# Reordering VectorE's adds and ScalarE's exponentials in the routing stage of a one-core decoder kernel

## The chip, the cores and the metric

The kernel runs on one core of a Trainium2 chip. The metric is the device time of one launch in microseconds (us); lower is better. All engine times below come from one profiled execution, whose own time stands in the table.

## What is computed

A decoder layer on x of 16 x 128 x 256 with post-norms: self-attention, a retention-like cross-attention, and a mixture of experts with a shared expert. The change lies in the routing of the mixture and in the shared expert beside it. Cut to that, with T = 2048 tokens:

```
scores = softmax(x @ gate_weight.T)                   # T x 64
topk_w, topk_idx = top_k(scores, 6)
w_dense = zeros(T, 64).at[tokens, topk_idx].add(topk_w)   # "kept" in the kernel
flat = w_dense[:, inv_mapping]                        # T x 8 x 8
scalar = flat.sum(-1)
soft = softmax(where(flat == 0, -1e9, flat), axis=-1)
sh = silu(x @ sh_gate_W.T) * (x @ sh_up_W.T) @ sh_down_W.T
y = einsum(experts(x, soft), scalar) + sh
```

## The kernel before

The program has three blocks one after another: self-attention, `cross_and_route`, and `experts`. The second half of `cross_and_route` is the stage of the change, about 472 to 554 us of the span. It works on four chunks (c = 0 to 3) of 512 tokens, each as four tiles of 128 tokens. The shared expert has 352 features, padded to three blocks (k = 0 to 2), so there are twelve units u = 3c + k; `shared(c, k)` is unit u.

Nothing plans the order: each engine has its instructions written out by hand in one queue, and runs them strictly in that order. Semaphores hold an instruction until its data is there. Matrix products in high precision are three TensorE matmuls (high x high, high x low, low x high; `product`, L45 to L50), so each operand is stored as a high part (a rounded copy, made by ScalarE) and a low part (what is left, a subtraction by VectorE or GpSimd).

For one chunk, the work goes through the engines like this:

- TensorE `logits(c)` (L993) multiplies tokens with the gate. VectorE `largest1(c)` (L1415, L1417) subtracts the maximum. ScalarE `exp1(c)` (L1207) takes the exponential. VectorE `choose(c)` (L1422 to L1439) divides by the sum, finds the six largest of 64 and leaves `kept`.
- TensorE `turn_kept(c)` (L1048) transposes it, ScalarE `take_kept(c)` (L1217) copies it to SBUF, TensorE `flat(c)` (L1060) applies the mapping.
- ScalarE `exp2(c)` (L1213) takes the second exponential from PSUM. VectorE `largest2(c)` (L1445, L1447) and `soften(c)` (L1453 to L1461) make the second softmax, `soft2`. L1455 is a tensor_scalar on 32 columns, L1461 a product of two SBUF operands.
- TensorE `soft_out(c)` (L1040) transposes it into PSUM. For c = 0 and 1 it writes the bank `y_bank[1]`, in which the second half of the shared expert's output lies, so it waits for `share_added` to reach 2(c + 1) (L1038): both `add_shared(c, 0)` and `add_shared(c, 1)` (L1403) must have taken the output out first. For c = 2 it waits for no add.
- ScalarE `soft_high(c)` (L1223, L1226) copies the transposed softmax out in six instructions, VectorE `split_soft(c)` (L1409) makes the low part, SyncE stores it to DRAM.
- Beside it, for each unit: TensorE `shared_in(c, k)`, 12 matmuls of 512 columns; ScalarE `silu_of(u)` (L1192); VectorE `shared(c, k)` (L1397), the product `inner`; ScalarE `high_inner(u)` (L1199), its high part; GpSimd `low_inner(u)` (L817), its low part. On ScalarE, `shared(c, k)` is `silu_of` followed by `high_inner`. TensorE `shared_out(c)`, 36 matmuls of 256 columns, needs the low parts of all three units of the chunk.

TensorE's order from chunk 0 on is: logits(1), shared_in(1,0), turn_kept(0), shared_in(1,1), flat(0), shared_out(0), logits(2), soft_out(0), shared_in(1,2), turn_kept(1), shared_in(2,0), flat(1), shared_out(1), logits(3), soft_out(1), shared_in(2,1), turn_kept(2), shared_in(2,2), flat(2), shared_in(3,0), soft_out(2), shared_in(3,1), turn_kept(3), shared_in(3,2), flat(3), shared_out(2), soft_out(3), shared_out(3).

GpSimd runs `low_inner(u)` in order of units. Between them it does `whole_x2(c)` (L593, a sum over 128x1024) after units 1 and 2, and pieces of the first expert's weights (`first_expert`, L820 to L845) after units 2 to 9: products (L622, L625), casts (L831, L832) and, after units 5 to 8, a subtraction over 128x576 (L836).

Of the kernel before, what the change touches and what calls it, by code (L numbers as in the profile page):

```python
# [27 lines left out]
SI = 3  # L28
# [620 lines left out]
def cross_and_route(nc, a, r, stats, ident, W, ctxT0, held, xT, xT32, Wroute, softT, share_of, soft_dram, stage, scale,  # L649
# [8 lines left out]
    with m.ctx:  # L658
# [453 lines left out]
        def _(act):  # L1112
# [74 lines left out]
            def silu_of(u):  # L1187

                act.wait_ge(up_ready, u + 1)
                if u >= 2:  # L1190
                    act.wait_ge(inner_ready, u - 1)
                act.activation(silu[u % 2], gate_bank[u % 2][:, :], ACT.Silu).then_inc(silu_ready, 1)  # L1192

            def high_inner(u):
                c, k = u // SI, u % SI
                act.wait_ge(inner_ready, u + 1)
                if c >= 2:
                    act.wait_ge(share_y, 2 * (c - 1))
                act.activation(innerT[c % 2][k].hi[:, :], inner[u % 2][:, :], ACT.Copy).then_inc(inner_hi, 1)  # L1199

            def shared(c, k):
                silu_of(c * SI + k)
                high_inner(c * SI + k)

            def exp1(c):
                act.wait_ge(less1_ready, c + 1)
                act.activation(e1[:, :], e1[:, :], ACT.Exp).then_inc(exp1_ready, 1)  # L1207

            def exp2(c):
                act.wait_ge(flat_ready, c + 1)  # L1210
                if c:
                    act.wait_ge(soft2_ready, c)
                act.activation(e2[:, :], token_bank[:, flat_at:flat_at + TT * FK], ACT.Exp).then_inc(exp2_ready, 1)  # L1213

            def take_kept(c):
                act.wait_ge(kept_turned, c + 1)
                act.activation(keptT[:, :], turned_bank[0:E, :], ACT.Copy).then_inc(keptT_ready, 1)  # L1217

            def soft_high(c):
                act.wait_ge(soft_turned, c + 1)  # L1220
                for n in range(GROUPS):
                    for at in (0, 2 * GR):
                        ins = act.activation(softT[n][at:at + GR, c * CT:(c + 1) * CT], soft_of(c, n), ACT.Copy)  # L1223
                    if c:
                        act.wait_ge(soft_stored, 16 * GROUPS * c)
                    act.activation(softT32[:, n * CT:(n + 1) * CT], soft_of(c, n), ACT.Copy).then_inc(softT32_ready, 1)  # L1226
# [6 lines left out]
            normalise_x2(CHUNKS)  # L1233
            silu_of(0)
            silu_of(1)
            high_inner(0)
            for i in range(2):
                high_x2(2 * (CHUNKS - 1) + i)
            high_inner(1)
            exp1(0)  # L1240
            shared(0, 2)
            shared(1, 0)
            take_kept(0)
            shared(1, 1)
            exp2(0)
            exp1(1)
            soft_high(0)
            shared(1, 2)
            take_kept(1)
            shared(2, 0)  # L1250
            exp2(1)
            exp1(2)
            soft_high(1)
            shared(2, 1)
            take_kept(2)
            shared(2, 2)
            exp2(2)
            exp1(3)
            shared(3, 0)
            soft_high(2)  # L1260
            shared(3, 1)
# [6 lines left out]
        def _(dve):  # L1268
# [130 lines left out]
            def add_shared(c, i):  # L1399
                t = c * TT + 2 * i  # L1400
                dve.wait_ge(share_y, 2 * c + i + 1)
                two = r[:, t * D:(t + 2) * D]
                dve.tensor_tensor(two, y_bank[i][:, :], two, ALU.add).then_inc(share_added, 1)  # L1403
# [8 lines left out]
            def largest1(c):  # L1412
                n = c + 1
                dve.wait_ge(logit_ready, n)
                dve.tensor_reduce(top1[:, :], tok3, AX.X, ALU.max).then_inc(top1_ready, 1)  # L1415
                dve.wait_ge(top1_ready, n)
                dve.tensor_tensor(e13, tok3, wide(top1, TT, E), ALU.subtract).then_inc(less1_ready, 1)  # L1417

            def choose(c):
                n = c + 1  # L1420
                dve.wait_ge(exp1_ready, n)
                dve.tensor_reduce(mass[:, :], e13, AX.X, ALU.add).then_inc(mass1_ready, 1)  # L1422
                dve.wait_ge(mass1_ready, n)
                dve.reciprocal(part[:, :], mass[:, :]).then_inc(part1_ready, 1)
                dve.wait_ge(part1_ready, n)
                dve.tensor_tensor(s3[:, :, 0:E], e13, wide(part, TT, E), ALU.mult).then_inc(soft1_ready, 1)

                dve.wait_ge(soft1_ready, n)
                for t in range(TT):  # L1430
                    ins = dve.max(top8[:, t * 8:(t + 1) * 8], soft1[:, t * EX:(t + 1) * EX])
                ins.then_inc(top8_ready, 1)
                dve.wait_ge(top8_ready, n)
                for t in range(TT):
                    ins = dve.match_replace(rest[:, t * EX:(t + 1) * EX], top8[:, t * 8:(t + 1) * 8],
                                            soft1[:, t * EX:(t + 1) * EX], 0.0)
                ins.then_inc(rest_ready, 1)
                dve.wait_ge(rest_ready, n)
                dve.tensor_tensor(kept[:, :].rearrange("p (t e) -> p t e", t=TT), s3[:, :, 0:E], rest3[:, :, 0:E],  # L1439
                                  ALU.subtract).then_inc(kept_ready, 1)  # L1440
# [9 lines left out]
            def soften(c):  # L1450
                n = c + 1
                dve.wait_ge(masked_ready2, n)
                dve.tensor_reduce(mass2[:, :], e2_8, AX.X, ALU.add).then_inc(mass2_ready, 1)  # L1453
                dve.wait_ge(mass2_ready, n)
                dve.tensor_scalar(mass2[:, :], mass2[:, :], 0.5, None, ALU.max).then_inc(guard_ready, 1)  # L1455
                dve.wait_ge(guard_ready, n)
                dve.reciprocal(part2[:, :], mass2[:, :]).then_inc(part2_ready, 1)
                dve.wait_ge(part2_ready, n)
                if c:
                    dve.wait_ge(soft_turned, c)  # L1460
                dve.tensor_tensor(soft2[:, :].rearrange("p (t k) -> p t k", k=F), e2_8, wide(part2, TT * F, F), ALU.mult  # L1461
                                  ).then_inc(soft2_ready, 1)
# [17 lines left out]
            largest2(0)  # L1480
            soften(0)
            add_shared(0, 0)
            choose(1)
            add_shared(0, 1)
            largest1(2)
            split_soft(0)
            shared(1, 2)
# [1 line left out]
            largest2(1)  # L1489
            soften(1)  # L1490
            add_shared(1, 0)
            choose(2)
            add_shared(1, 1)
            largest1(3)
            split_soft(1)
            shared(2, 1)
# [625 lines left out]
```

## Time and profile before

| | us |
|---|---|
| median of 3 runs | 936.45 (934.12 to 937.34) |
| the profiled execution's own time | 934.76 |
| its span, first to last instruction | 933.1 |
| TensorE matmul busy over the span | 877.2 (94%) |
| VectorE, ScalarE, GpSimd busy | 626.1, 538.2, 353.1 |
| stretch 470 to 554 us: TensorE busy | 69.88 of 84 |
| mean granted TensorE clock, whole span / 470 to 554 | 0.983 / 0.90 |

The span is the time between the first and the last instruction on the core; the own time is 1.7 us longer. Busy times overlap between engines. The granted clock is the share of TensorE's full clock (2.4 GHz) that it had; 0.50 is the lower level (1.2 GHz).

### The profile page before, as it was taken

How to read it: one execution, taken by the hardware profiler on the slowest of the kernel's cores; microseconds unless marked ns; L12 is line 12 of the kernel's file. 1: busy time of each engine (PE TensorE's matmuls, PEld its weight loads, DVE VectorE, ACT ScalarE, POOL GpSimd, SP SyncE). 2: the span in 40 equal slices, each digit the busy share in tenths (PEclk: the TensorE clock that was granted, in tenths of full speed). 3: DMA queues.
4: the chain of work that ended last, by engine and by line, in shares of the span. 5: the costliest groups of instructions: out<-in, count | busy, mean ns of one | idle time of the engine just before them, and what ended most of it. 6: DMA issues, size and time to landing. Idle time of an engine off the chain costs nothing. (4 is left out here: it accounts for less than half of the span.)

```text
span 933.1 us, 15873 instructions
## 1 busy us (share of the span) xinstructions
PE 877.2 (94%) x5624; PEld 788.5 (85%) x5624; DVE 626.1 (67%) x1312; ACT 538.2 (58%) x1268; POOL 353.1 (38%) x258
## 2 busy tenths in 40 slices
PE   6899999999999999798998789999999999999993
PEld 6899999999999999687877677888888888888883
DVE  5656565646564646565765546888887887888886
ACT  5655555555565646325564646666656565666554
POOL 2722222222222212030154315574757575757431
PEclk9999999999999999999998799999999999999997
DMA  6300000000000000230000030212112020200002
GB/s 231 111 2 23 1 22 0 22 0 22 0 22 0 11 0 13 65 129 1 1 1 6 8 103 28 89 28 83 61 51 87 29 92 24 87 23 23 24 1 90
DMA packets 16828, 37.71 MB, mean 40 GB/s; under 512 B 2576, under 2 KB 7312, under 8 KB 15632
## 3 DMA queue, kind: packets, MB, share of 16 engines
q1 hardware_dynamic: 16144, 35.03, 10.9%
q0 software_dynamic: 640, 2.10, 0.7%
q8 instruction: 27, 0.44, 0.2%
q14 instruction: 17, 0.14, 0.0%
HBM read 34.50 MB, written 2.62 MB: 40 GB/s over the span
## 5 line engine op out<-in xcount | busy, mean ns | idle before, releaser
L242 POOL TENSOR_TENSOR att_probs<-att_probs,att_share 128x512 f32<-128x512 f32 x64 | 66.4, 1039 | 193.6 <-DVE att_share L528 193.6
L432 ACT ACTIVATE att_probs<-att_score,att_bias 128x128 f32<-128x128 f32 x256 | 90.7, 381 | 41.4 <-DVE att_bias L519 41.2
L1648 POOL TENSOR_TENSOR all_xT_lo<-moe_inner,all_xT_lo 128x512 fp32r<-128x512 f32 x64 | 82.5, 1290 | 83.2 <-ACT all_xT_lo L1834 80.6
L1640 POOL TENSOR_TENSOR all_xT_hi<-moe_xe,all_xT_hi 128x1024 fp32r<-128x1024 f32 x31 | 74.4, 2401 | 63.4 <-ACT all_xT_hi L1788 62.6
L565 DVE SCALAR_TENSOR_TENSOR att_OT_lo<-att_mix,att_bv,att_OT_hi 128x512 fp32r<-128x512 f32 x64 | 45.8, 750 | 58.1 <-ACT att_OT_hi L470 58.1
L1834 ACT ACTIVATE all_xT_lo<-moe_inner 128x512 fp32r<-128x512 f32 x64 | 40.3, 629 | 76.1 <-DVE moe_inner L1905 76.1
L470 ACT ACTIVATE att_OT_hi<-att_mix,att_bv 128x512 fp32r<-128x512 f32 x64 | 43.6, 704 | 66.1 <-PE att_mix L50 66.1
L48 PE MATMUL att_proj<-att_xT_hi,att_Wq_hi 128*128 128x256 f32 x256 | 74.9, 293 | 0.5
L48 PE MATMUL att_acc<-att_Wo_hi,att_OT_hi 128*128 128x256 f32 x256 | 73.0, 285 | 1.6 <-DVE att_OT_lo L565 1.6
L50 PE MATMUL att_proj<-att_xT_hi,att_Wq_lo 128*128 128x256 f32 x256 | 72.2, 282 | 0.0
L49 PE MATMUL att_proj<-att_xT_lo,att_Wq_hi 128*128 128x256 f32 x256 | 72.1, 282 | 0.0
L49 PE MATMUL att_acc<-att_Wo_lo,att_OT_hi 128*128 128x256 f32 x256 | 72.0, 281 | 0.0
L50 PE MATMUL att_acc<-att_Wo_hi,att_OT_lo 128*128 128x256 f32 x256 | 72.0, 281 | 0.0
L303 PEld LDWEIGHTS att_score<-att_KT,att_QT 128*128 128x128 f32 x512 | 62.4, 196 | 10.8 <-issue 6.4
L303 PE MATMUL att_score<-att_KT,att_QT 128*128 128x128 f32 x512 | 64.7, 281 | 6.0 <-DVE att_QT L509 3.8
L1905 DVE TENSOR_TENSOR moe_inner<-moe_gu,moe_silu 128x512 f32<-128x512 f32 x64 | 44.0, 688 | 27.0 <-PE moe_gu L1713 12.1
L448 ACT ACTIVATE att_PT_hi<-att_mix 128x512 fp32r<-128x512 f32 x64 | 37.8, 625 | 34.2 <-PE att_mix L361 34.2
L432 ACT ACTIVATION_READ_ACCUMULATOR att_probs<-att_score,att_bias 128x1 f32 x256 | 56.1, 219 | 0.0
L1867 DVE TENSOR_TENSOR moe_xe<-moe_xe,all_xT 128x512 f32<-128x512 f32 x64 | 44.3, 692 | 17.5 <-PE moe_xe L1687 16.5
L1915 DVE SCALAR_TENSOR_TENSOR all_r<-moe_y,moe_shares,all_r 128x256 f32<-128x256 f32 x128 | 52.8, 475 | 0.0
L1828 ACT ACTIVATE moe_silu<-moe_gu 128x512 f32<-128x512 f32 x64 | 37.9, 592 | 24.0 <-PE moe_gu L50 21.2
L48 PEld LDWEIGHTS att_proj<-att_xT_hi,att_Wq_hi 128*128 128x128 f32 x256 | 48.5, 190 | 2.0 <-ACT att_KT L422 2.0
(287 smaller groups left out, 2856.8 us busy)
## 6 DMA issues: line engine op xcount, KB each, us to landing
all_stage<-in_expert_w SPq DMA_DIRECT2D x8, 1152.0 KB, 5.1
moe_spread<-soft_dram SPq DMA_DIRECT2D x64, 128.0 KB
all_scale<-in_expert_scale SPq DMA_DIRECT2D x8, 320.0 KB, 5.5
att_xT<-in_xT SPq DMA_DIRECT2D x8, 256.0 KB, 3.1
att_stage<-in_Wq SPq DMA_DIRECT2D x4, 512.0 KB, 5.1
att_stage<-in_Wo SPq DMA_DIRECT2D x4, 512.0 KB, 4.6
att_x_tok<-in_x_tok POOLq DMA_DIRECT2D x8, 256.0 KB, 3.1
out<-all_r SPq DMA_DIRECT2D x4, 512.0 KB, 3.0
```

Of the source, the lines that this page charges most:

```text
L48: pe.matmul(out, left.hi, right.hi, start=first, stop=False, **more)
L49: pe.matmul(out, left.hi, right.lo, start=False, stop=False, **more)
L50: return pe.matmul(out, left.lo, right.hi, start=False, stop=last, **more)
L242: pool.tensor_tensor(p3, p3, each, ALU.mult).then_inc(prob_ready, 1)
L303: mm = pe.matmul(score[b][:, h * S:(h + 1) * S], QT[j % 2][:, h * TOK + b * S:h * TOK + (b + 1) * S], KT[:, j % KV * TOK + b * S:j % KV * ...
L432: ins = act.activation(p_[:, c], score[b][:, c], ACT.Exp, bias=bias[b][:, h:h + 1], scale=SCALE, accum_out=m_[:, h:h + 1])
L565: dve.scalar_tensor_tensor(o4(OT.lo), mix[b][:, :].rearrange("p (h q) -> p h q", h=G), bv[:, j:j + 1], o4(OT.hi).bitcast(F32), ALU.add, AL ...
L1640: pool.tensor_tensor(xe[u % 2].lo[:, :], xe32[:, :], xe[u % 2].hi[:, :].bitcast(F32), ALU.subtract).then_inc(xe_lo, 1)
L1648: pool.tensor_tensor(innerT[u % 2].lo[at], inner[at], innerT[u % 2].hi[at].bitcast(F32), ALU.subtract).then_inc(inner_lo, 1)
L1867: dve.tensor_tensor(xe32[:, k * CT:(k + 1) * CT], xe_bank[:, :], xT32[:, k * B * S + c * CT:k * B * S + (c + 1) * CT], ALU.add).then_inc(x ...
L1905: dve.tensor_tensor(inner[rows, cols], up, silu[rows, cols], ALU.mult).then_inc(inner_ready, 1)
L1915: dve.scalar_tensor_tensor(here, y_bank[t // 2][:, t % 2 * D:(t % 2 + 1) * D], shares[:, e * B + at:e * B + at + 1], here, ALU.mult, ALU.a ...
```

## The change

Two edits in written-out orders; no instruction is added or removed.

- VectorE: for chunks 0 and 1, `add_shared(c, 1)` moves from behind `choose(c + 1)` to ahead of it.
- ScalarE: `exp1(0)` moves ahead of `high_inner(0)`, the two last `high_x2` and `high_inner(1)`. For the units 4, 6 and 8, `shared` is taken apart: `silu_of(u)` stays, and `high_inner(u)` moves behind `exp2(c)` and `exp1(c + 1)`.

```
@@ ScalarE
             normalise_x2(CHUNKS)
             silu_of(0)
             silu_of(1)
+            exp1(0)
             high_inner(0)
             for i in range(2):
                 high_x2(2 * (CHUNKS - 1) + i)
             high_inner(1)
-            exp1(0)
             shared(0, 2)
             shared(1, 0)
             take_kept(0)
-            shared(1, 1)
+            silu_of(SI + 1)
             exp2(0)
             exp1(1)
+            high_inner(SI + 1)
             soft_high(0)
             shared(1, 2)
             take_kept(1)
-            shared(2, 0)
+            silu_of(2 * SI)
             exp2(1)
             exp1(2)
+            high_inner(2 * SI)
             soft_high(1)
             shared(2, 1)
             take_kept(2)
-            shared(2, 2)
+            silu_of(2 * SI + 2)
             exp2(2)
             exp1(3)
+            high_inner(2 * SI + 2)
             shared(3, 0)
             soft_high(2)
@@ VectorE
             largest2(0)
             soften(0)
             add_shared(0, 0)
+            add_shared(0, 1)
             choose(1)
-            add_shared(0, 1)
             largest1(2)
             split_soft(0)
             shared(1, 2)
@@ VectorE
             soften(1)
             add_shared(1, 0)
+            add_shared(1, 1)
             choose(2)
-            add_shared(1, 1)
             largest1(3)
             split_soft(1)
```

## Rows read from the trace of the kernel before

**Rows 1.** Waits, 470 to 565 us: who waited for whom, total us, times, longest.
```profile
DVE all_share_of L1445 <- ACT cross_e L1213: 9.6, 4, 2.4
...
PE cross_bank L1040 <- DVE all_r L1403: 7.4, 2, 4.4
...
PE cross_bank L1040 <- DVE cross_soft L1461: 2.7, 2, 2.1
```

**Rows 2.** Timeline of TensorE: start, us, line and operation, [idle before <- releaser].
```profile
491.93 1.89 PE L993 MATMUL cross_bank<-cross_Wr,all_xT 128*128 128x64 f32 x16
498.20 1.03 PE L1040 MATMUL cross_bank<-all_ident,cross_soft 128*64 128x128 f32 x4 [4.38 <-DVE all_r L1403]
...
506.70 1.10 PE L1060 MATMUL cross_bank<-cross_onehot,cross_keptT 64*128 64x64 f32 x8 [0.22 <-ACT cross_keptT L1217]
...
511.94 1.89 PE L993 MATMUL cross_bank<-cross_Wr,all_xT 128*128 128x64 f32 x16
516.89 1.03 PE L1040 MATMUL cross_bank<-all_ident,cross_soft 128*64 128x128 f32 x4 [3.07 <-DVE all_r L1403]
...
525.93 1.10 PE L1060 MATMUL cross_bank<-cross_onehot,cross_keptT 64*128 64x64 f32 x8
...
532.09 0.63 PE L1040 MATMUL cross_bank<-all_ident,cross_soft 128*64 128x128 f32 x4 [2.11 <-DVE cross_soft L1461]
```

**Rows 3.** Timeline of VectorE, same columns.
```profile
479.31 1.54 DVE L1426 TENSOR_TENSOR cross_soft<-cross_e,cross_part 128x256 f32<-128x256 f32 x1
...
491.55 0.81 DVE L1455 TENSOR_SCALAR cross_mass<-cross_mass 128x32 f32<-128x32 f32 x1
...
492.78 1.05 DVE L1461 TENSOR_TENSOR cross_soft<-cross_e,cross_part 128x256 f32<-128x256 f32 x1
...
497.37 0.68 DVE L1403 TENSOR_TENSOR all_r<-cross_bank,all_r 128x512 f32<-128x512 f32 x1
...
531.61 0.42 DVE L1461 TENSOR_TENSOR cross_soft<-cross_e,cross_part 128x256 f32<-128x256 f32 x1
```

**Rows 4.** Timeline of ScalarE, same columns.
```profile
390.70 1.28 ACT L1117 ACT_TABLE_LOAD   x1 [0.27 <-DVE cross_mv L1272]
...
487.94 0.63 ACT L1199 ACTIVATE cross_inner_hi<-cross_inner 128x512 fp32r<-128x512 f32 x1 [0.76 <-DVE cross_inner L1397]
488.60 1.28 ACT L1213 ACT_TABLE_LOAD   x1
489.89 0.38 ACT L1213 ACTIVATE cross_e<-cross_bank 128x256 f32<-128x256 f32 x1
...
499.27 1.18 ACT L1223 ACTIVATE all_softT<-cross_bank 32x512 fp32r<-32x512 f32 x2 [8.69 <-PE cross_bank L1040]
...
504.18 0.60 ACT L1192 ACTIVATE all_ctxT<-cross_bank 128x512 f32<-128x512 f32 x1
505.54 0.63 ACT L1199 ACTIVATE cross_inner_hi<-cross_inner 128x512 fp32r<-128x512 f32 x1 [0.76 <-DVE cross_inner L1397]
506.07 0.57 ACT L1217 ACTIVATE cross_keptT<-cross_bank 64x512 f32<-64x512 f32 x1
```

**Rows 5.** Timeline of GpSimd, same columns.
```profile
478.20 2.37 POOL L593 TENSOR_TENSOR all_xT<-all_xT_hi,all_xT_lo 128x1024 f32<-128x1024 f32 x1
...
491.17 1.15 POOL L832 CAST all_W_hi<-all_stage 128x1152 fp32r<-128x1152 f32 x1
492.28 1.27 POOL L817 TENSOR_TENSOR cross_inner_lo<-cross_inner,cross_inner_hi 128x512 fp32r<-128x512 f32 x1
...
507.47 1.42 POOL L836 TENSOR_TENSOR all_W_lo<-all_stage,all_W_hi 128x576 fp32r<-128x576 f32 x1
```

**Rows 6.** Busy time by stretch: PE, PEld, DVE, ACT, POOL, then granted clock, DMA.
```profile
432.00:434.00 2.00, 0.67 (x4) 0.24 (x2) 0.25 (x1) 2.00 (x7) 0.00 (x0) 1.00 0.00 0
492.00:498.20 6.20, 1.82 (x18) 1.72 (x16) 5.96 (x22) 0.00 (x0) 2.83 (x3) 0.75 0.00 0
498.20:501.60 3.40, 3.40 (x11) 2.72 (x12) 1.12 (x3) 2.28 (x4) 0.00 (x0) 0.50 0.00 0
```

More of the change, by code:

```diff
@@ L1235, in _ @@
             silu_of(1)
+            exp1(0)
             high_inner(0)
@@ L1239, in _ @@
             high_inner(1)
-            exp1(0)
             shared(0, 2)
@@ L1243, in _ @@
             take_kept(0)
-            shared(1, 1)
+            silu_of(SI + 1)
             exp2(0)
             exp1(1)
+            high_inner(SI + 1)
             soft_high(0)
@@ L1249, in _ @@
             take_kept(1)
-            shared(2, 0)
+            silu_of(2 * SI)
             exp2(1)
             exp1(2)
+            high_inner(2 * SI)
             soft_high(1)
@@ L1255, in _ @@
             take_kept(2)
-            shared(2, 2)
+            silu_of(2 * SI + 2)
             exp2(2)
             exp1(3)
+            high_inner(2 * SI + 2)
             shared(3, 0)
@@ L1482, in _ @@
             add_shared(0, 0)
+            add_shared(0, 1)
             choose(1)
-            add_shared(0, 1)
             largest1(2)
@@ L1491, in _ @@
             add_shared(1, 0)
+            add_shared(1, 1)
             choose(2)
-            add_shared(1, 1)
             largest1(3)
```

## The prediction, written before the change was run

> **What bounds the kernel now.** I read the slices of the page first: TensorE is busy for 94% of the span, and the one dent is near 470 to 554 us, the stage that the change touches. So only TensorE's idle time and slow clock there can be won. The waits of the stage [rows 1] name who ends that idle time: 7.4 us for the add L1403 and 2.7 us for L1461, all ahead of `soft_out`; and VectorE waits 4 x 2.4 us for `exp2`. The timeline of TensorE [rows 2] gives the places: idle for 4.38 us before `soft_out(0)` at 498.20, for 3.07 before `soft_out(1)` at 516.89, for 2.11 before `soft_out(2)` at 532.09. Call these starts S0, S1, S2, and those of `flat(1)` and `flat(2)` F1 (506.70) and F2 (525.93). The windows [rows 6] show that the clock also fell to 0.50 after the first gap, so the first 3.4 us of work behind it ran at half pace.
>
> Behind S2 both orders are the same instructions with the same neighbours. So the change is worth what it moves S2, and I replay the stretch up to S2 with the durations of the rows.
>
> **The adds.** `soft_out(0)` started 0.15 us behind the end of the second add (497.37 + 0.68 = 498.05) [rows 2, 3], though its own data, `soft2`, was there at 492.78 + 1.05 = 493.83. Between them lie `add_shared(0,0)`, `choose(1)` (some 3 us) and `add_shared(0,1)`. With the adds together, two of 0.68 that start 0.60 apart, the second ends 0.60 + 0.68 - 0.08 = 1.2 us behind `soft2` (the first starts 0.08 before `soft2` ends, as neighbours do in this trace) and `soft_out` starts 1.35 behind it, not 4.37: 3.0 us. `choose(c+1)` comes 0.6 later relative to `soft2`, but still some 1.9 us earlier relative to what waits for it: `turn_kept` is queued behind a whole `shared_in`, which takes 2.8 us at full clock. So the delay of `choose`, and of `largest1` and `split_soft` behind it, is covered by that; without the cover it costs 0.6 per chunk.
>
> **What is late next.** From S0 on a chain through ScalarE takes over. With `soft_out` at full clock (0.63, as in the row at 532.09, and 0.04 to the next engine), `soft_high` starts; from it to the silu 504.18 - 499.27 = 4.91 (six copies and a table load); 1.36 to the high part; 0.53 to `take_kept`; 0.57 + 0.06 to `flat(1)` [rows 2, 4]. Sum 8.10. TensorE would be free at about S0 + 6.4, so it now idles some 1.6 us before `flat(1)`, an idle that before was filled with half-clock work (F1 - S0 = 8.50; F2 - S1 = 9.04).
>
> **The exponentials.** `exp2` was preceded by the high part (0.63) and a table load (1.28) [rows 4]. The number of loads stays: Copy causes none. Where the load may run is not shown for this line. Bounds: it stands behind the wait for `flat`, as L1117's load did, which started only when VectorE released it [rows 4]; or ahead of it, which gives 0.66 more per chunk. I take the row's case. Then `exp2` ends 1.10 + 0.02 + 1.28 + 0.01 + 0.38, about 2.8 us behind the start of `flat`, against 3.8 before: 1.0 earlier in chunks 1 and 2. In chunk 0 `flat(0)` ended about 487.7 (`logits(2)` at 491.93 less the 5.24 between F1 and 511.94, plus 1.10), so `exp2(0)` gains 0.9.
>
> What pays for this is GpSimd. The rows at 491.55 and 492.78 show L1455 and L1461 taking 0.81 and 1.05 us, L1461 against 0.42 at 531.61: they end just behind the cast (492.32) and the subtraction (493.55) that GpSimd was running [rows 3, 5]. L1426 did so too, at 1.54, ending 0.28 behind GpSimd's sum (480.57). VectorE is held for the instruction in flight, and gets in between two of them: L1455 ended at 492.36 although GpSimd's next had begun. The Trainium skill (SBUF — State Buffer, section Who interferes with whom) says that a VectorE instruction with two SBUF inputs, or a tensor_scalar in its two-port mode, and a GpSimd instruction that reads SBUF exclude each other for the whole instruction; by that rule the sum is the -7.6 below, without it the -10.5 of the first rival. The trace agrees with it for all three.
>
> In chunks 1 and 2 GpSimd was quiet when `soften` ran. Now `high_inner(6)` and `(8)` follow the exponentials, so `low_inner` starts some 0.9 us behind `exp2`'s end (`exp1` is of `exp2`'s size, 0.38, the high part takes 0.63, and neighbours overlap a little) and runs 1.3 (1.27 at 492.28), to 2.2; L1455 comes at 491.55 - 490.27 = 1.28 behind `exp2`, into it, and is held to 2.2; L1461 follows at 2.7 and is held by the weights' subtraction (1.42) [rows 5] to 3.9. Without holds `soft2` would be there at 2.3. So the hold takes 1.6 and the earlier `exp2` gives 1.0: the ScalarE edit costs 0.6 net in chunks 1 and 2.
>
> In chunk 0 GpSimd is busy without a break in either order, so L1461 is again held, to about 1.7 us earlier than now; 0.5 of that is from `exp1(0)`.
>
> **exp1(0).** It moves ahead of four copies, and delays these by its load and itself, 1.28 + 0.4; `choose(0)` then waits for `split_x2` behind those copies and starts where it did, within 0.15. What changes is the hold: L1426 lost 1.12 to a sum of 2.37 us [rows 3, 5], and the sum now stands behind the delayed `low_inner(1)`. Bounds: 1.1 earlier (no hold) and 1.4 later (held by both). I take 0.5 earlier: held for the rest of the 1.3 us subtraction and again briefly at L1439. TensorE, which idles 0.6 for `kept(0)`, can use no more than about that.
>
> **The sum.** S0: `soft2(0)` at 492.1, adds, 493.5 (before 498.20; -4.7). TensorE comes out of `logits(2)` at 493.82 - 0.5 = 493.3 [rows 2], so its 4.38 us of idle time go. F1 = 493.5 + 8.1 = 501.6 (-5.1). S1 = F1 + 2.8 + 3.9 + 1.35 = 509.65 (-7.2); TensorE is free at F1 + 5.24 + 1.89 = F1 + 7.1, so it idles 0.9. F2 = 517.75 (-8.2). S2 = F2 + 2.8 + 3.9 + 0.06 = 524.5 (-7.6); TensorE idles 2.7, more than the 2.11 of now. Of -7.6 the adds alone would give -7.1 (soft2(0) at 493.83, S0 495.2, S1 510.75, F2 518.85, S2 = F2 + 6.16 = 525.0). The queues of SyncE and the DMAs in it are not reordered; the stores wait for `soft_high` and move with it.
>
> Against the profiled execution's own 934.76 that is 927.2. That execution lies 1.7 below the median of the runs, 936.45, so I predict 928.8 as the median.
>
> **Rivals.**
> - *No holds.* The port costs nothing new. Then S1 is bound by TensorE (F1 + 7.2) and S2 = F2 + 5.2: S2 at 521.6, -10.5, 926.0. Against it: three held rows.
> - *The table load runs ahead of its wait.* 0.66 more in chunks 1 and 2: -8.9, 927.5. Against it: L1117's row.
> - *The clock falls in the new gaps* (1.6 before F1 and F2). Half clock after F1 delays S1 by about 0.9, and 0.5 more at F2: -6.2, 930.2. Idle of 1.33 in 432 to 434 left the clock at 1.00 [rows 6], while 2.11 and more ended in a fall.
> - *VectorE doesn't get in between GpSimd's instructions* and is held for GpSimd's whole queue: `choose(0)` +1.4, `soft2(0)` +3, S1 and S2 +0.6 each: S2 near 531.5, no difference: 936. Against it: L1455's end at 492.36.
> - *Slower: TensorE's clock stays at 0.50.* TensorE has some 24 us of full-clock work from S0 to S2. The four idle spots come 6 to 10 us apart; if each kept the clock down, the work would take up to 48 us and S2 would come at 541.4, +9.3: 945.8. It decides once some 29 us between S0 and S2 are at half clock (24 + 29/2 = 38.6, the time to 532.09). Against it: now the clock is back after 3.4 us of work behind a gap of 4.38 [rows 6], and the new gaps are shorter.
> - *The edit does nothing*, as an order is not what bounds: excluded nearly, since [rows 2] shows the add as releaser.
>
> **Chances.** The forecast 0.55, no holds 0.12, the load ahead 0.12, the clock in the new gaps 0.13, GpSimd's whole queue 0.05, slower 0.03. A measurement of this kernel can tell about 0.3% (2.8 us) from no change; all but the last two are beyond that. So faster 0.91, same 0.06, slower 0.03. Range 924.5 to 932.3: from the rival without holds, with 1.5 for the spread of runs (934.12 to 937.34), to the rival of the clock with the later end of `exp1(0)`'s bound.
>
> **What the profile would show.** The idle before `soft_out(0)` under 0.5, before `soft_out(1)` near 0.9, before `soft_out(2)` near 2.7; new idle of 1.6 before `flat(1)` and `flat(2)`, released by `take_kept`; the clock at 1.00 from 492 to 520; L1455 and L1461 of chunks 1 and 2 at about 1.1 and 1.2 us; `exp2` ending 2.8 behind `flat`'s start. The forecast is wrong if the experts' stage changes length, if S1 and S2 keep their distance to `flat`, or if the exponentials bring more table loads.

## The result, and the profile after

| | before | after |
|---|---|---|
| median of six runs, us | 934.93 (934.02 to 937.34) | 927.98 (925.89 to 928.71) |
| ratio of the runs | | 0.9919, 95% interval 0.9901 to 0.9936 |
| profiled execution: own time, span | 934.76, 933.1 | 928.71, 927.0 |

So the change is 0.8% faster, clear of noise, and 927.98 lies 0.8 below the 928.8 that was forecast. Part of that closeness is luck. The forecast took 7.6 from a median of 936.45; with all six runs that median is 934.93, and the medians differ by 6.95. The steps did not all hold either, and two misses cancelled.

To compare traces I count from the start of `logits(0)` (468.52 before, 469.79 after; the 1.27 between them is spread of the earlier blocks). The stage ends, here, with the first matmul of the experts' block. S0, S1, S2 are the starts of `soft_out`, F1 and F2 those of `flat`, as in the prediction. From S2 to the end the prediction moved everything by 7.6; there the trace shows another 0.6. The clock, which fell behind S2 before (0.53 from 532.4 to 535.9 us), now stayed up (1.00 from 525.4 to 529).

| us from `logits(0)` | S0 | F1 | S1 | F2 | S2 | stage length | experts' first 10 us |
|---|---|---|---|---|---|---|---|
| before | 29.68 | 38.18 | 48.37 | 57.41 | 63.57 | 85.39 | 9.94 |
| forecast | 24.98 | 33.08 | 41.13 | 49.23 | 55.98 | 77.8 | 9.94 |
| after | 24.95 | 33.01 | 41.56 | 49.62 | 55.65 | 76.85 | 11.23 |

The last column is the time from the first matmul of the experts to the first one on `low_pair`. The stage is 8.54 shorter, but the span only 6.1: 1.27 is the later start of `logits(0)`, and 1.29 was lost in the experts' first 10 us.

The timeline of TensorE in the changed kernel, beside [rows 2] (start, us, line, idle before and its releaser; lines of VectorE and behind it are 3 higher than before):

```profile
494.74 0.60 PE L1040 MATMUL cross_bank<-all_ident,cross_soft 128*64 128x128 f32 x4 [0.26 <-DVE all_r L1406]
...
502.80 1.35 PE L1060 MATMUL cross_bank<-cross_onehot,cross_keptT 64*128 64x64 f32 x8 [1.44 <-ACT cross_keptT L1217]
...
511.35 0.60 PE L1040 MATMUL cross_bank<-all_ident,cross_soft 128*64 128x128 f32 x4
...
519.41 1.10 PE L1060 MATMUL cross_bank<-cross_onehot,cross_keptT 64*128 64x64 f32 x8 [1.54 <-ACT cross_keptT L1217]
...
525.44 0.63 PE L1040 MATMUL cross_bank<-all_ident,cross_soft 128*64 128x128 f32 x4 [0.39 <-DVE cross_soft L1464]
```

The idle of 4.38, 3.07 and 2.11 us before `soft_out` is 0.26, none and 0.39 now. What is new is 1.44 and 1.54 before `flat`, released by ScalarE's `take_kept`, as forecast. But `flat(1)` took 1.35 instead of 1.10, and S1 has no idle before it at all: TensorE itself was late. The windows of the changed kernel (busy time of PE, PEld, DVE, ACT, POOL, then the granted clock) say why:

```profile
502.80:504.00 1.20, 1.20 (x8) 1.17 (x8) 0.69 (x1) 1.18 (x2) 1.20 (x2) 0.80 0.05 14
504.00:507.00 3.00, 3.00 (x15) 2.92 (x15) 1.98 (x4) 1.73 (x4) 2.16 (x2) 0.51 0.00 0
507.00:509.00 2.00, 2.00 (x20) 2.00 (x19) 1.93 (x4) 0.00 (x0) 1.48 (x2) 1.00 0.00 0
...
548.00:551.00 3.00, 3.00 (x13) 2.86 (x13) 1.15 (x2) 1.06 (x1) 0.42 (x1) 0.50 0.43 147
```

After an idle of 1.44 us the clock was at its lower level (0.50, 1.2 GHz) for 3 us in the midst of `shared_out(1)`. The last row is the start of the experts' block: there the clock fell too, behind an idle of 2.4 us that both kernels have. That goes with the 1.3 us of the last column; why the clock is taken as the cause is shown with whole_again below.

ScalarE, GpSimd and VectorE around `exp2(1)` in the changed kernel, in the same columns:

```profile
503.24 1.28 ACT L1213 ACT_TABLE_LOAD   x1
504.54 0.38 ACT L1213 ACTIVATE cross_e<-cross_bank 128x256 f32<-128x256 f32 x1
```
```profile
505.82 1.28 POOL L817 TENSOR_TENSOR cross_inner_lo<-cross_inner,cross_inner_hi 128x512 fp32r<-128x512 f32 x1 [0.84 <-ACT cross_inner_hi L1199]
507.06 1.42 POOL L836 TENSOR_TENSOR all_W_lo<-all_stage,all_W_hi 128x576 fp32r<-128x576 f32 x1
```
```profile
506.20 0.94 DVE L1458 TENSOR_SCALAR cross_mass<-cross_mass 128x32 f32<-128x32 f32 x1
507.17 0.35 DVE L1460 RECIPROCAL cross_part<-cross_mass 128x32 f32<-128x32 f32 x1
507.56 1.20 DVE L1464 TENSOR_TENSOR cross_soft<-cross_e,cross_part 128x256 f32<-128x256 f32 x1
```

The table load began at 503.24, while `flat(1)`, for which `exp2` waits, ended only at 502.80 + 1.35 = 504.15. So the load runs ahead of the wait, and `exp2` ended 2.12 behind F1, not 2.8. L1458 and L1464 (L1455 and L1461 before) were held by GpSimd for 0.94 and 1.20 us as forecast; L1464 ended 0.28 behind GpSimd's L836 (508.48), the same 0.28 as L1426 before [rows 3, 5].

### The profile page after: what moved, and what is told of

Read it like the earlier page. It is cut to its first block and busy times, and to the rows that moved or that the text cites. A ratio compares the mean times of both kernels' runs of the same rounds, so it can differ in the third digit from the quotient of the medians.

```text
span 927.0 us, 15873 instructions
## 1 busy us (share of the span) xinstructions
PE 874.4 (94%) x5624; PEld 786.8 (85%) x5624; DVE 631.7 (68%) x1312; ACT 536.8 (58%) x1268; POOL 352.7 (38%) x258
## 5 line engine op out<-in xcount | busy, mean ns | idle before, releaser
L48 PE MATMUL att_proj<-att_xT_hi,att_Wq_hi 128*128 128x256 f32 x256 | 74.7, 292 | 0.4
L303 PEld LDWEIGHTS att_score<-att_KT,att_QT 128*128 128x128 f32 x512 | 62.5, 196 | 11.2 <-issue 6.4
L48 PEld LDWEIGHTS att_acc<-att_Wo_hi,att_OT_hi 128*128 128x128 f32 x256 | 48.2, 188 | 2.3 <-DVE att_OT_lo L565 2.0
```

Of the source, the lines that this page charges most:

```text
L48: pe.matmul(out, left.hi, right.hi, start=first, stop=False, **more)
L303: mm = pe.matmul(score[b][:, h * S:(h + 1) * S], QT[j % 2][:, h * TOK + b * S:h * TOK + (b + 1) * S], KT[:, j % KV * TOK + b * S:j % KV * ...
```

## The experiments

Ratios and medians are of runs beside the kernel before on the same chip; intervals are 95%. All lengths are counted as in the table above, each from one profiled execution.

| run | median, us | ratio to before | S0 | S1 - F1 | S2 - F2 | stage length | first 10 us |
|---|---|---|---|---|---|---|---|
| adds_only | 928.93 | 0.9937 (0.9924 to 0.9950) | 26.66 | 8.56 | 5.86 | 78.60 | 11.26 |
| scalar_only | 934.79 | 1.0005 (0.9996 to 1.0014) | 28.89 | 10.37 | 6.27 | 84.83 | 9.96 |
| adds_exp1 | 927.65 | 0.9924 (0.9911 to 0.9937) | 26.20 | 8.57 | 5.87 | 78.16 | 9.96 |
| adds_chunk0 | 925.83 | 0.9901 (0.9886 to 0.9915) | 24.97 | 8.53 | 5.87 | 76.89 | 11.24 |
| pieces_moved | 927.34 | 0.9930 (0.9911 to 0.9949) | 24.97 | 6.97 | 5.28 | 75.81 | 9.97 |
| filled | 926.80 | 0.9911 (0.9897 to 0.9926) | 24.95 | 6.96 | 5.41 | 76.48 | 11.10 |
| filled_pieces | 927.18 | 0.9911 (0.9895 to 0.9927) | 24.98 | 6.96 | 4.68 | 76.62 | 11.26 |
| filled_tail | 928.02 | 0.9923 (0.9909 to 0.9937) | 24.96 | 6.96 | 4.69 | 77.96 | 9.94 |
| whole_again | 926.36 | 0.9901 (0.9886 to 0.9917) | 24.94 | 7.31 | 6.01 | 75.63 | 9.96 |
| adds_chunk0_again | 925.50 | 0.9890 (0.9873 to 0.9906) | 24.96 | 7.17 | 5.87 | 75.40 | 9.96 |
| filled6 | 925.41 | 0.9890 (0.9874 to 0.9907) | 24.98 | 7.33 | 6.01 | 75.25 | 9.95 |
| filled6_tail | 924.38 | 0.9869 (0.9849 to 0.9889) | 24.94 | 6.97 | 5.16 | 74.69 | 9.95 |

**Which edit carries the gain.** Two runs with one engine's edit each.

```
VectorE, adds_only (scalar_only has all the rest of the change):
-            choose(1)
             add_shared(0, 1)
+            choose(1)
...
-            choose(2)
             add_shared(1, 1)
+            choose(2)
```

> VectorE's edit alone. Stage length is the time from the start of logits(0) to the first matmul of the experts' block: 85.4 us before, 76.9 after the whole change. Theory (the adds carry the gain, a chain through ScalarE is late next): S0 3.0 earlier, F1 3.4, S2 6.0 to 7.1 earlier, depending on whether TensorE's clock falls in the new idle before flat(1) and flat(2); stage length 78.3 to 79.4, time 6.0 to 7.1 below the kernel before (ratio 0.992 to 0.994). Rival (the exponentials carry it): stage length near 85, ratio 1.000.

> ScalarE's edit alone. Theory: 1.7 earlier at S0 (exp1(0) and exp2(0)); in chunks 1 and 2 exp2 ends 1.7 earlier, as its table load runs ahead of the wait, and VectorE's L1455 and L1461 lose 1.6 of it to GpSimd, so S1 and S2 gain nothing more: stage length 83.7, ratio 0.998. Rival without holds: S2 another 3 earlier, stage length 80.5, ratio 0.995. Rival that the exponentials carry the gain: 77 to 78.

The timeline of TensorE, first of adds_only, then of scalar_only:

```profile
496.07 0.60 PE L1040 MATMUL cross_bank<-all_ident,cross_soft 128*64 128x128 f32 x4 [1.51 <-DVE all_r L1403]
...
504.14 1.10 PE L1060 MATMUL cross_bank<-cross_onehot,cross_keptT 64*128 64x64 f32 x8 [1.54 <-ACT cross_keptT L1217]
```
```profile
497.89 1.04 PE L1040 MATMUL cross_bank<-all_ident,cross_soft 128*64 128x128 f32 x4 [4.20 <-DVE all_r L1406]
```

The adds alone shorten the stage by 6.79 us of the whole change's 8.54, with S0 3.02 earlier (3.0 was forecast). The medians differ by 5.7, a little under the 6.0 that were expected at least. The idle of 4.38 is 1.51, and what is left of it is the time until `soft2` and the two adds behind it. ScalarE's edit alone does nothing that the times can show (ratio 1.0005), and only 0.56 in the stage: 4.20 us of idle before `soft_out(0)` stay. The rival that the exponentials carry the gain is refuted. But the expectation for scalar_only missed: S0 came 0.79 earlier, not 1.7. VectorE in scalar_only shows where the rest went:

```profile
491.48 1.14 DVE L1464 TENSOR_TENSOR cross_soft<-cross_e,cross_part 128x256 f32<-128x256 f32 x1
492.55 0.68 DVE L1406 TENSOR_TENSOR all_r<-cross_bank,all_r 128x512 f32<-128x512 f32 x1
...
493.80 1.32 DVE L1429 TENSOR_TENSOR cross_soft<-cross_e,cross_part 128x256 f32<-128x256 f32 x1
```

`soft2(0)` was ready at 492.62, which is 1.7 earlier from `logits(0)` than before (23.62 against 25.31). But now L1429, in `choose(1)`, ran into GpSimd's next instruction and took 1.32 instead of 0.43: 0.89 of the 1.7 was lost there. With the adds ahead of `choose` that hold is off the path, which is why the two edits together shorten the stage by more (8.54) than their single runs add up to (6.79 + 0.56).

**The parts of ScalarE's edit.**

```
adds_exp1: adds_only, and
+            exp1(0)
             high_inner(0)
...
-            exp1(0)
adds_chunk0: adds_exp1, and
-            shared(1, 1)
+            silu_of(SI + 1)
             exp2(0)
             exp1(1)
+            high_inner(SI + 1)
```

> The adds and exp1(0) moved; the units 4, 6 and 8 as before. Theory: 0.5 less than adds_only, all of it at kept(0) (L1426 held for a shorter time): stage length 0.5 below that of adds_only. Rival (exp1(0) gains nothing or pays by delayed copies): equal or longer.

> The adds, exp1(0) and the exponentials ahead of high_inner(4); the units 6 and 8 as before, so no hold by GpSimd in chunks 1 and 2. Theory: exp2 there ends 1.7 later than in the whole change and the holds of 1.6 are gone, so S1 - F1 and S2 - F2 are within 0.2 of the whole change's: stage length 76.9 to 77.2, ratio to before as the whole change, 0.992. Rival (the exponentials of chunks 1 and 2 bring a gain of their own): stage length 79 to 80.

`exp1(0)` shortened the stage by 0.44 (78.60 to 78.16), as forecast. The unit of chunk 0 gave another 1.27 (to 76.89), all but 0.04 of it at S0, and with it the stage is as long as with the whole change (76.85): the reordered units 6 and 8 bring nothing. The groups by line and shape of 500 to 530 us (count, busy us, mean ns) show what they pay with, first the whole change, then adds_chunk0 (its lines are 2 lower), followed by its `exp2(1)` in the timeline of ScalarE (its F1 is at 502.26):

```profile
L1464 DVE TENSOR_TENSOR cross_soft<-cross_e,cross_part 128x256 f32<-128x256 f32 x2 | 2.4, 1206 | 0.1
L1458 DVE TENSOR_SCALAR cross_mass<-cross_mass 128x32 f32<-128x32 f32 x2 | 1.9, 937 | 0.1
```
```profile
L1462 DVE TENSOR_TENSOR cross_soft<-cross_e,cross_part 128x256 f32<-128x256 f32 x2 | 0.8, 424 | 0.1
L1456 DVE TENSOR_SCALAR cross_mass<-cross_mass 128x32 f32<-128x32 f32 x2 | 0.4, 182 | 0.1
```
```profile
505.38 0.39 ACT L1213 ACTIVATE cross_e<-cross_bank 128x256 f32<-128x256 f32 x1
```

The holds cost 0.78 + 0.76 = 1.54 us per chunk. Without the reordered units `exp2` ends 505.77 - 502.26 = 3.51 behind F1, with them 2.12, so they give 1.39: 0.15 less than they cost. In whole_again and adds_chunk0_again, below, where the clock hides nothing at S1, the difference is 0.14 at both S1 - F1 and S2 - F2, in favour of adds_chunk0.

**Whether the holds or the clock bind S1.** 

```
pieces_moved: the whole change, and on GpSimd
-                if 2 <= u < 10:
-                    first_expert(u - 2)
+                for n in {2: (0,), 3: (1,), 4: (2,), 5: (3,), 7: (4, 5), 9: (6, 7)}.get(u, ()):
+                    first_expert(n)
filled: the whole change, and in flat(c), behind the waits on less1_ready and masked_ready2
(the two waits at the end stood ahead of these and have moved behind the products)
+                if c in (1, 2):
+                    for _ in range(12):
+                        pe.matmul(token_bank[:, flat_at:flat_at + P], ident[:, :], ident[:, :], start=True, stop=True)
                 pe.wait_ge(keptT_ready, c + 1)
                 pe.wait_ge(onehot_ready, 1)
filled_pieces: both
filled_tail: both, and behind shared_out(3)
+            keep_busy(pe, turned_bank, ident, 12)
```

> The whole change, and GpSimd's weight pieces that followed units 6 and 8 now follow 7 and 9 (its pieces of unit 7 too), so nothing of GpSimd runs beside L1461 (L1464 in the changed kernel) in chunks 1 and 2, while low_inner still runs beside L1455. Theory: L1461 falls from 1.20 to 0.42 us and L1455 stays at 0.94; but S1 and S2 are bound by TensorE (half clock behind the idle before flat), so the stage length falls by 0.4 at most (76.9 to 76.5). Rival (the holds are on the path): 1.5 shorter, 75.3.

> The whole change, and TensorE multiplies the identity 12 times into the flat area before it waits for take_kept in chunks 1 and 2, which fills the idle of 1.5 us there. Theory (that idle lets the clock fall and the half-clock matmuls of shared_out bind S1): F1 - S0 stays at 8.1, the clock stays at 1.00 behind F1 and F2, S1 - F1 falls from 8.55 to 7.3, S2 - F2 stays at 6.0 (bound by soft2); stage length 75.6. Rival (the clock costs nothing there): 76.9.

> Both of the above. Theory: with the clock up, the holds are on the path and taking L1461's away now pays: S1 - F1 7.15, S2 - F2 5.3; stage length 74.7, ratio to before 0.989.

> As filled_pieces, and 12 identity products more at the very end of TensorE's queue in this block, where it idles for 2.4 us until the next block. Theory (that idle is why the experts' first 10 us take 9.95 in some runs and 11.25 in others): from the first matmul of the experts to the first moe_gu on low_pair 9.9 to 10.0 us; otherwise as filled_pieces. Rival (that is the DMA's or another engine's): 11.2 stays.

pieces_moved in the timelines of VectorE and TensorE:

```profile
505.05 0.95 DVE L1458 TENSOR_SCALAR cross_mass<-cross_mass 128x32 f32<-128x32 f32 x1
...
506.42 0.43 DVE L1464 TENSOR_TENSOR cross_soft<-cross_e,cross_part 128x256 f32<-128x256 f32 x1
```
```profile
501.65 1.10 PE L1060 MATMUL cross_bank<-cross_onehot,cross_keptT 64*128 64x64 f32 x8 [1.45 <-ACT cross_keptT L1217]
...
508.62 0.60 PE L1040 MATMUL cross_bank<-all_ident,cross_soft 128*64 128x128 f32 x4
```

With no instruction of GpSimd beside it L1464 is back at 0.43, and L1458, which still meets `low_inner`, is held as before. But S1 - F1 fell to 6.97, which neither theory had (the stage, 75.81, lies between their 76.5 and 75.3): behind an idle of 1.45 us, as long as in the changed kernel, `flat` took 1.10 and the clock stayed at 1.00. So the same idle is not always followed by a fall, and one profile doesn't tell the two causes apart. The moved pieces also cost something: from S2 to the end the stage took 22.45 instead of 21.20, and L1442 in `choose(3)` was held for 1.19 beside them.

`filled` was badly sized. The timeline of TensorE shows 12 products as 24 records that take 2.84 us, twice the idle:

```profile
499.75 2.84 PE L1058 MATMUL cross_bank<-all_ident 128*128 128x128 f32 x24
502.52 1.10 PE L1063 MATMUL cross_bank<-cross_onehot,cross_keptT 64*128 64x64 f32 x8
```

So F1 came 9.2 behind S0 instead of 8.1 and the filling ate most of what it saved: stages of 76.48 and 76.62, where 75.6 and 74.7 were expected. It did keep the clock up: it is 1.00 in the 3 us behind `flat(1)` and behind `flat(2)` in all three kernels with it, and S1 - F1 is 6.96. Part of that 6.96 comes from the late F1 itself, as the table load was over before `flat(1)` ended, and `exp2` ended 1.51 behind F1. filled_tail had the experts' first 10 us at 9.94 at a clock of 1.00, against 11.26 at 0.58 in filled_pieces, which differs from it only by the products at the end of the block. Those too were too many, and the stage grew by as much (77.96). As other kernels without them had 9.96, this pair alone doesn't show that the products did it.

**The fall from one execution to the next, and the right size.**

```
filled6: filled with range(6)
filled6_tail: filled_tail with 6 products in each of the three places
```

> The changed kernel itself, once more, on the chip of the three below. Both theories: ratio to before 0.990 to 0.994. Its profile shows whether the clock falls behind F1 and F2 in every execution: if the fall depends on when the idle comes, S1 - F1 is either 8.5 or 7.0 and the first 10 us of the experts either 9.95 or 11.2.

> adds_chunk0 once more beside it. Theory (the reordered units 6 and 8 give nothing): equal to the whole change within 0.2%. Rival (the two holds cost time in the whole change): 1 to 2 us faster than it.

> As filled, with 6 identity products instead of 12, which took 2.8 us and delayed flat by 1.2. Theory: F1 - S0 8.1, S1 - F1 7.0, S2 - F2 5.9, stage length 75.3 against 76.9; time 1.5 below the whole change where that has the fall, the same where it hasn't.

> As filled_tail with 6 products instead of 12 in all three places. Theory: S1 - F1 7.0, S2 - F2 5.3, stage length 74.6, and 9.95 for the first 10 us of the experts; the fastest so far, ratio to before 0.988 to 0.990.

whole_again is the changed kernel once more. Its rows of TensorE and one window:

```profile
501.43 1.10 PE L1060 MATMUL cross_bank<-cross_onehot,cross_keptT 64*128 64x64 f32 x8 [1.45 <-ACT cross_keptT L1217]
508.74 0.60 PE L1040 MATMUL cross_bank<-all_ident,cross_soft 128*64 128x128 f32 x4 [0.19 <-DVE all_r L1406]
```
```profile
503.30:505.00 1.70, 1.70 (x18) 1.70 (x17) 1.35 (x4) 1.07 (x3) 0.86 (x2) 1.00 0.00 0
```

The program is the same, the idle before F1 is within 0.01 the same, and this time the clock stayed at 1.00 behind it and in the start of the experts' block. S1 - F1 is 7.31, the sum of VectorE's path (2.12 to the end of `exp2`, 3.84 with the holds to `soft2`, 1.35 for the adds), S1 is released by the add, and the experts' first 10 us are back at 9.96: the stage is 1.22 shorter and the span of 923.2 is 3.8 below that of the first profile, of which 1.36 is the earlier `logits(0)`. The times point the same way: in the first set, five executions with a mean clock of 0.987 took 927.6 to 928.7, and the one with 0.992 took 925.9. In whole_again's own set the order is looser: the one with 0.987 took 926.95, two with 0.990 took 927.6 and 927.8.

adds_chunk0_again is 0.86 below whole_again in the medians, inside both spreads (924.9 to 927.8, 924.7 to 926.4). By the lengths it is 0.23 better, not the 1 to 2 us of the rival; the times alone would not exclude the lower end of that.

filled6 came out as whole_again did (7.33, 6.01), not at 7.0 and 5.9, though its stage of 75.25 is the 75.3 that was expected. With the clock up, S1 is bound by VectorE's path with its holds: the second add ended at 507.93, 0.15 before S1. filled6_tail has filling and moved pieces, so it takes away the fall and the hold of L1464. First one row and two windows (behind F1 and F2) of filled6, then the end of the block in filled6_tail:

```profile
522.16 0.63 PE L1040 MATMUL cross_bank<-all_ident,cross_soft 128*64 128x128 f32 x4 [1.94 <-DVE cross_soft L1467]
```
```profile
501.85:504.85 3.00, 3.00 (x27) 3.00 (x27) 1.93 (x5) 1.84 (x4) 2.16 (x2) 1.00 0.00 0
517.25:520.25 3.00, 2.97 (x13) 2.11 (x12) 1.93 (x5) 2.97 (x5) 2.17 (x2) 1.00 0.02 5
```
```profile
541.35 1.50 PE L57 MATMUL cross_bank<-all_ident 128*128 128x128 f32 x12
544.11 0.47 PE L1694 MATMUL moe_xe<-all_softT,all_W_hi 96*128 96x512 f32 x1 [1.26 <-PEq L85]
```

The idle of 2.41 is 1.26, S1 - F1 is 6.97 and S2 - F2 5.16. It has the lowest median of all: 924.38, ratio 0.9869 (0.9849 to 0.9889). Beside the changed kernel on the same chip (926.36) that is 2.0 us less, with four runs against six, and the two spreads just touch (922.47 to 924.93, 924.91 to 927.82); the mean clock of its executions was 0.992 to 0.994, against 0.987 to 0.992.

Over all profiles: of the seven with the new idle and no filling, the clock fell behind F1 in four (0.50 to 0.60 over the 3 us behind `flat`) and behind F2 in all seven (0.51 to 0.70); of the five with filling it fell in none, at either place. In the experts' block it fell in five of the twelve profiles without products at the end, and in neither of the two with them, which is too few to show that those products matter.

## Why the prediction was right, point by point

- **The adds**: right in mechanism. S0 moved by 3.02 with them alone (3.0 forecast). At S2 they gave 6.35 of the whole change's 7.92 (7.1 of 7.6 forecast); the fall of the clock behind F1 cost that run 8.56 - 7.17 = 1.4, the 7.17 being S1 - F1 in adds_chunk0_again, where `exp2` has the same distance and the clock stayed up. `choose` later cost nothing; it even covers a hold.
- **What is late next**: right. F1 - S0 was 8.06 (8.10 forecast), TensorE idled 1.44 and 1.54 there (1.6), released by `take_kept`.
- **The exponentials**: this step failed in one term. The table load was taken to stand behind the wait for `flat`, by L1117's row; the trace shows it ahead of it, so `exp2` ended 2.12 behind F1 and not 2.8. That was the second rival, at 0.12. The price that GpSimd takes for it was right: forecast 3.9 from `exp2`'s end to `soft2`, measured 3.84. What `exp2` was compared with was mis-sized too: the 3.8 before holds for chunk 2 of the kernel before, chunk 1 had 3.52, and with the adds together both have 3.51. So `exp2` gained 1.4, where 1.0 was forecast, and units 6 and 8 cost 0.14 each, not 0.6.
- **The clock**: this step failed too, in the profiled execution. The forecast took it to stay up behind the new idle; it fell after 1.44 us (the third rival, at 0.13, which priced it at 0.9 there), which made S1 - F1 8.55 where VectorE's path gives 7.31, and again ahead of the experts, which added 1.29 where the forecast had no change. A longer experts' stage was one of its signs of being wrong; the sign came, from the clock and not from the order. whole_again shows the same kernel without either. The forecast S1 (41.13) lies between the two (41.56 and 40.31) because the late `exp2` stood in for the clock. Behind F2 the clock fell in both profiles (0.50 from 521 to 524 us in the first, 0.55 from 518.4 to 521.5 in whole_again). There it cost nothing, as `soft2` set S2. Of the idle before `soft_out(2)`, 0.39 where 2.7 was forecast, the earlier `exp2` took 0.7 (S2 - F2 was 6.03, not 6.76), and the fall 1.6: filled6, with the same distance and the clock up, idles 1.94 there.
- **exp1(0)**: right, 0.44 in the stage and 0.46 at S0 against 0.5. In the changed kernel L1429 and L1442 took 0.73 and 0.94, so it is paid in part by a new hold, as argued.
- **No holds, GpSimd's whole queue, slower**: refuted. VectorE was held in each case to the end of the instruction in flight and got in before the next (L1458 ended at 507.14, GpSimd's next had begun at 507.06). The sum of the first, 521.6 for S2, does not come out of its own terms: 501.6 + 7.2 + 8.1 + 5.2 is 522.1, so -10.0 and not -10.5.

## What to carry to other kernels

When an instruction of one engine frees a buffer that the bounding engine waits for, put it ahead of work whose reader is queued behind something long; here that alone was worth 5.7 us of some 7. Before moving work so that an engine gets to its next step earlier, look at what GpSimd will then be doing beside it: VectorE's instructions with two SBUF inputs and its tensor_scalar lost to it what the reordering gave. And an idle of 1.5 us in TensorE cost 1.2 to 1.4 us more at half clock in one execution and nothing in the next. In the profiles with products in that idle the clock stayed up; too many of them cost what they saved, and with the right number the gain over the changed kernel was at the edge of what the runs can tell apart.

## What was not expected of the hardware

The table load of ScalarE ran ahead of its activation's wait: it began 0.91 us before `flat(1)` ended. An idle of about 1.45 us in front of the same instructions was followed by the clock's fall in one profiled execution (0.51 from 504 to 507 us) and not in another (1.00), and about 2.4 us ahead of the experts' block by 9.94 to 9.96 or by 11.2 us for the same first work. What decides between the two was not tried.
